# Two uncapped attentions with their projections, norm and closings in one block of interleaved streams, on one Trainium2 core

### Which function is being tuned?

```python
# third layer, second half: 16 heads, D = 16
fused = x @ (Wa * col_scale)                    # q, k, v; part of q and k swapped by use_ra
scores = einsum('bhtd,bhsd->bhts', Qf, Kf) / sqrt(16)
attn = softmax(where(causal, scores, min))
x = layernorm(x + (attn @ V) @ Wp)
# fourth layer, first half: 8 query heads, 1 key/value head, D = 32
q, k, v = x @ q_proj.T, x @ k_proj.T, x @ v_proj.T
q, k = rope(rmsnorm(q)), rope(rmsnorm(k))
x = layernorm(x + softmax(causal(q @ k.T * scale)) @ v @ o_proj.T)
# then the experts of the fourth layer
```

### Which lines change?

All seven stages become generators of one class, `Rear`, that each engine runs in one block without a barrier between them; semaphores alone order the stages. The loop over heads is unrolled in full. Scores and maxima now share one ring of single banks in the order of use (`range(3)`, so three banks in this diff; projections and closings use the same banks), and the scores come in segments of 4 blocks, 9 a head, with 9 exponentials of 512 columns a head in place of 5 of up to 1024. Six tiles of probabilities replace five wider ones. The values are weighted in three bursts of three segments. The norm and rotation work in chunks of tokens (3, 3 and 2 tiles) while the projection goes on. The closings work on pairs of tokens' tiles, take their square roots by halves, and turn X through one bank. In `p2` DVE moves V out of PSUM, and the loads of its weights go out one stage later than before. The transposing bank of the capped attention gets the same bookkeeping, and its division moves one segment earlier.

```diff
-            project_tokens(nc, core, "p2", XT, WS["wa"], ...)
-            attention(nc, core, "a2", QK, V, Y, (ident, identf, negq), D=16, NH=16, ..., U=4)
-            close_layer(nc, core, "c5", X, XT, identf, eps, dense(YT, W["wp"]), light=True, turning=(Y, YT, 4))
...
-                    project_tokens(nc, core, "p3", XT, both("w3"), ..., SQ, xt_loads, fill=ring)
-                    norm_rope(nc, core, "r3", QK, SQ, 9, 32, *ROPE[1], True, 3)
-                attention(nc, core, "a3", QK, V, Y, (ident, identf, negq), D=32, NH=8, ..., U=4)
-                close_layer(nc, core, "c6", X, XT, identf, eps, dense(YT, W["w3o"]), light=True, turning=(Y, YT, 2))
+                behind = Rear(nc, c, core, "rear", X, XT, W, spare, YT, Vh, wa, (wa_sent, 32), both("w3"), ...)
+                with nc.Block() as block:
+                    @block.tensor
+                    def _(pe):
+                        weave(behind.tensor(pe))
...
+class Rear:
+        ring = [c.enter_context(psum(nc, f"{name}_ring{i}", [P, CH], F32)) for i in range(3)]
+        O = c.enter_context(psum(nc, f"{name}_o", [P, CH], F32))
+            p2 = Resident(..., ring + [O], [[(QK, 0, 512)], [(V, 0, C)]], ...)
+            a2 = KeyAttention(..., ring, O, turner, Pb, Vh, ..., D=16, NH=16, k0=256, kper=True, scale=0.25)
+            c5 = TurnedClose(..., [(a2.y_done, 16)], W["wp"], identf, eps, ring, O, turner, ...)
+            p3 = Resident(nc, core, name + "_p3", XT, W3, [(c5.taken, 4)], ring, ..., SQ)
+            n3 = KeyNorm(...)
+        a3 = KeyAttention(..., ring, O, turner, Pb, None, ..., D=32, NH=8, k0=256, kper=False, scale=1.0 / 16.0)
+        c6 = TurnedClose(..., [(a3.y_done, 8)], W["w3o"], identf, eps, ring, O, turner, ...)
+
+class KeyAttention:
+    ROWS, BLOCKS, NS, NPB, AHEAD, INFLIGHT = 96, 4, 9, 6, 3, 4
+    GROUPS = {1: (-1, (6, 7, 8)), 4: (0, (0, 1, 2)), 7: (0, (3, 4, 5))}
+    CHUNKS_AT = (2, 1, 1, 2, 1, 1, 2, 1, 1)
...
+        self.uses = [("max", n, i) for n in range(2) for i in range(self.NC)]
+        for n in range(NH):
+            for s in range(self.NS):
+                self.uses.append(("seg", n, s))
+                self.uses += [("max", n + 2, i) for i in self.chunks_of(n, s)]
+
+    def wait_tile(self, pe, use):
+        k = self.at[use] - len(self.ring)
+        if k >= 0:
+            kind, n, i = self.uses[k]
+            if kind == "seg":
+                pe.wait_ge(self.exp_done, n * self.NS + i + 1)
+            else:
+                pe.wait_ge(self.mx_taken, n * self.NC + i + 1)
...
+        for n in range(NH + 1):
+            for s in range(NS):
+                yield self.step(n, s)
+                if n < NH:
+                    scores(n, s)
+                    for i in self.chunks_of(n, s):
+                        maxima(n + 2, i)
+                if s in self.GROUPS:
+                    d, segs = self.GROUPS[s]
+                    if 0 <= n + d < NH:
+                        weigh(n + d, segs)
+                if s == 2 and n + self.AHEAD < NH:
+                    turn_part(n + self.AHEAD, 0)
+                if s == 3 and n:
+                    turn_out(n - 1)
+                if s == 5 and n + self.AHEAD < NH:
+                    turn_part(n + self.AHEAD, 1)
+                if s == 6 and n + 1 < NH:
+                    turn_maxima(n + 1)
...
+class KeyNorm:
+    CHUNKS = ((0, 3), (3, 6), (6, 8))
...
+class TurnedClose:
+        def turn(j):
+            pe.wait_ge(self.normed, 2 * (j + 1))
+            if j:
+                pe.wait_ge(self.taken, j)
+            for t in (2 * j, 2 * j + 1):
+                for k in range(KC):
+                    a = (t % 2) * C + k * P
+                    last = nc.tensor.transpose(self.bank[:, a:a + P], self.X[:, t, k * P:(k + 1) * P], ...)
+            last.then_inc(self.turned, 1)
```

More of the change, by code:

```diff
@@ L185, in stamps @@
     return lambda x: float(np.interp(x, xs, ys))
[L188 to L239, removed]
@@ L243, in norm_rope @@
[L243 to L305, removed]
@@ L862, in tile_places, with __init__, claim, until @@
     return {t: (x // NG, x % NG) for x, t in enumerate(order)}
+class Turner:
+    def __init__(self, bank):
+        self.bank, self.released = bank, None
+    def claim(self, pe):
+        if self.released:
+            pe.wait_ge(*self.released)
+    def until(self, sem, n):
+        self.released = sem, n
 class Project:
@@ L1050, in __init__ @@
         self.RC = sb("RC", [P, self.NSL, self.NG])
-        self.Pb = [sb(f"P{i}", [P, SEG0 * P]) for i in range(self.NPB)]
-        self.Sp = [x[:, 0:SEG0 * P] for x in banks[0:2]]
-        self.TP = banks[2][:, :].bitcast(BF16)
-        self.TO = banks[2][:, 0:self.NSL * P]
-        self.O = banks[3]
+        self.Pb = [sb(f"P{i}", [P, blocks * P]) for i in range(self.NPB)]
+        self.Sp = [x[:, 0:blocks * P] for x in banks[0:2]]
+        self.TP = turner.bank[:, :].bitcast(BF16)
+        self.TO = turner.bank[:, 0:self.NSL * P]
+        self.O = banks[2]
         self.cast, self.q_stacked, self.k_stacked, self.pool_link = S("cast"), S("q_stacked"), S("k_stacked"), S("pool")
@@ L1281, in tensor @@
                     turn(*after[-1])
[L1282 to L1285 removed]
+                d, segs = self.groups.get(s, (0, ()))
+                if 0 <= n + d < NH:
+                    for x in segs:
+                        weigh(n + d, x)
                 if s == 3 and n:
[L1287 to L1288 removed]
                     turn_out(n - 1)
@@ L1530, in _, with __init__, bank, tensor @@
                     start_loads(sp, loads)
+class Resident:
+    def __init__(self, nc, core, name, XT, W, ready, banks, moves, when, squares=None):
+        S = lambda n: core.sem(f"{name}_{n}")
+        self.nc, self.XT, self.W, self.ready, self.banks, self.moves, self.when, self.squares = (
+            nc, XT, W, ready, banks, moves, when, squares)
+        cols = W[0].shape[2]
+        self.parts = [(a, min(a + 512, cols)) for a in range(0, cols, 512)]
+        self.made = [S(f"made{i}") for i in range(len(self.parts))]
+        self.moved = [S(f"moved{i}") for i in range(len(self.parts))]
+        self.DEEP = len(banks) // len(self.parts)
+    def bank(self, t, i):
+        return self.banks[(t * len(self.parts) + i) % len(self.banks)]
+    def tensor(self, pe):
+        for t in range(NT):
+            yield self.when(t)
+            if t == 0:
+                for w in self.ready:
+                    pe.wait_ge(*w)
+            for i, (a, e) in enumerate(self.parts):
+                if t >= self.DEEP:
+                    pe.wait_ge(self.moved[i], t - self.DEEP + 1)
+                mms = [m for k in range(KC) for m in pairs([x[:, k, t * P:(t + 1) * P] for x in self.XT],
+                                                           [w[:, k, a:e] for w in self.W])]
+                for j, (x, w) in enumerate(mms):
+                    last = self.nc.tensor.matmul(self.bank(t, i)[:, 0:e - a], x, w, start=(j == 0),
+                                                 stop=(j == len(mms) - 1))
+                last.then_inc(self.made[i], 1)
+    def scalar(self, act):
+        nc = self.nc
+        for t in range(NT):
+            yield self.when(t)
+            act.wait_ge(self.made[0], t + 1)
+            src = self.bank(t, 0)
+            if self.squares is not None:
+                nc.scalar.activation(self.squares[:, t, :], src[:, 0:self.squares.shape[2]], ACT.Square)
+            for j, (dst, u, v) in enumerate(self.moves[0]):
+                last = nc.scalar.activation(dst[:, t, :], src[:, u:v], ACT.Copy)
+            last.then_inc(self.moved[0], 1)
+    def vector(self, dve):
+        if len(self.parts) == 1:
+            return
+        for t in range(NT):
+            yield self.when(t)
+            dve.wait_ge(self.made[1], t + 1)
+            (dst, u, v), = self.moves[1]
+            self.nc.vector.tensor_copy(dst[:, t, :], self.bank(t, 1)[:, u:v]).then_inc(self.moved[1], 1)
@@ new lines, with __init__, sums, wide @@
+class TurnedClose:
+    PAIRS = NT // 2
+    def __init__(self, nc, c, core, name, X, XT, Y, YT, places, ready, W, identf, eps, banks, bank, turner, when):
+        S = lambda n: core.sem(f"{name}_{n}")
+        self.nc, self.X, self.XT, self.Y, self.YT, self.ready, self.W = nc, X, XT, Y, YT, ready, W
+        self.identf, self.eps, self.banks, self.bank, self.turner, self.when = identf, eps, banks, bank, turner, when
+        self.at = {t: s * (max(g for _, g in places.values()) + 1) + g for t, (s, g) in places.items()}
+        self.y_turned, self.y_taken, self.made, self.var_done, self.root, self.scaled = (
+            S("y_turned"), S("y_taken"), S("made"), S("var"), S("root"), S("scaled"))
+        self.normed, self.turned, self.high_taken, self.taken, self.link = (
+            S("normed"), S("turned"), S("high_taken"), S("taken"), S("v"))
+        sb = lambda n, shape: c.enter_context(sbuf(nc, f"{name}_{n}", shape, F32))
```

(157 more changed lines are left out.)

1017 lines of the change are left out of this document (496 added, 521 removed).

### Where does the old version spend its time?

One profiled execution on the slowest core, in us unless ns is written; L12 is line 12 of the kernel. 1 busy time (PEld: TensorE's weight loads), 2 busy tenths in 40 slices (PEclk: granted clock), 3 DMA queues, 4 the chain that ended last, 5 costly groups with the idle time before them and its releaser, 6 DMA issues. The chain is left out here.

```text
span 4251.8 us, 80658 instructions
## 1 busy us (share of the span) xinstructions
PE 3450.7 (81%) x30440; PEld 2509.3 (59%) x30546; DVE 2382.5 (56%) x5530; ACT 1960.0 (46%) x3124; POOL 957.8 (23%) x1688
## 2 busy tenths in 40 slices
PE   0678978697997887869898798887889879786998
PEld 0455755475765565547666575564666557555676
DVE  5326558565444566755554545866454364585656
ACT  1684236443665334634367423553446643264431
POOL 2300114223220203321321011323132102143212
PEclk9898989798998798969899889897999879798899
DMA  8001000100211100010120100001012110001012
GB/s 306 12 21 60 6 1 1 53 2 31 76 33 41 60 6 1 1 52 2 53 71 29 63 26 6 2 13 41 1 68 66 46 60 6 1 2 43 1 53 95
DMA packets 52147, 160.29 MB, mean 38 GB/s; under 512 B 7718, under 2 KB 9128, under 8 KB 47176
## 3 DMA queue, kind: packets, MB, share of 16 engines
q1 hardware_dynamic: 51784, 155.41, 10.2%
HBM read 132.71 MB, written 22.68 MB: 37 GB/s over the span
## 5 line engine op out<-in xcount | busy, mean ns | idle before, releaser
L759 DVE TENSOR_REDUCE a_MX<-a_S 128x1 f32<-128x512 f32 (+2 forms) x864 | 445.8, 551 | 79.5 <-PE a_S L576 61.1
L703 ACT ACTIVATE a_P<-a_S 128x1024 f32<-128x1024 f32 (+1 forms) x360 | 333.8, 939 | 301.5 <-PE a_S L549 301.4
L572 PE MATMUL a_S<-a_KT,a_QT 96*128 96x512 bf16 (+2 forms) x864 | 303.0, 362 | 65.4 <-DVE a_MX L759 55.6
L1303 ACT ACTIVATE next_a_P<-next_bank 128x1024 f32<-128x1024 f32 (+1 forms) x240 | 225.3, 939 | 237.8 <-PE next_bank L1231 196.9
L549 PE MATMUL a_S<-a_QT,a_KT 99*128 99x128 bf16 (+6 forms) x1680 | 291.8, 281 | 3.8 <-ACT a_P L703 2.6
L2653 POOL TENSOR_TENSOR h_hl<-h_g,h_hh 128x512 fp32r<-128x512 f32 (+1 forms) x102 | 131.0, 1285 | 453.3 <-DVE h_hh L119 453.3
L1310 ACT ACTIVATE next_a_P<-next_a_P 128x1024 f32<-128x1024 f32 (+1 forms) x240 | 231.4, 966 | 0.0
L612 PE MATMUL a_O<-a_P,a_Vh 128*32 128x128 f32 (+1 forms) x5184 | 225.2, 276 | 3.6 <-POOL a_P L313 1.2
L313 POOL TENSOR_SCALAR_AFFINE_SELECT a_P<-a_P 128x128 f32<-128x128 f32 (+2 forms) x360 | 126.4, 363 | 377.5 <-ACT a_P L703 357.1
L612 PEld LDWEIGHTS a_O<-a_P,a_Vh 128*32 128x32 f32 (+1 forms) x5184 | 182.0, 118 | 24.0 <-issue 11.4
L1255 PE MATMUL next_bank<-next_a_P,next_a_Vh 128*32 128x128 f32 x3456 | 152.0, 292 | 54.2 <-ACT next_a_P L1310 38.2
(11 more groups left out here) (1145 smaller groups left out, 10002.4 us busy)
## 6 DMA issues: line engine op xcount, KB each, us to landing
h_shares<-gates SPq DMA_DIRECT2D x48, 256.0 KB, 4.4
f3uph<-cut_wup_h SPq DMA_DIRECT2D x12, 768.0 KB, 5.6
f3upl<-cut_wup_l SPq DMA_DIRECT2D x12, 768.0 KB, 7.2
f_w0f<-tern_w0f SPq DMA_DIRECT2D x6, 1024.0 KB, 6.7
f3dnh<-cut_wdn_h SPq DMA_DIRECT2D x15, 384.0 KB, 3.4
f3dnl<-cut_wdn_l SPq DMA_DIRECT2D x15, 384.0 KB, 4.0
X<-in_x SPq DMA_DIRECT2D x8, 512.0 KB, 3.7
out_tokens<-X SPq DMA_DIRECT2D x8, 512.0 KB, 2.6
```

Source lines behind the costliest of these rows:

```text
L572: last = nc.tensor.matmul(dst, QT[0:ROWS, u, 0, qb * P:(qb + 1) * P], KT[0:ROWS, u if kper else 0, 0, a * P:e * P], start=True, stop=(e <= ...
L703: nc.scalar.activation(Pb[(u * NS + s) % NPB][:, 0:w], src[:, 0:w], ACT.Exp, scale=50.0 if cap else scale).then_inc(exp_done, 1)
L759: nc.vector.tensor_reduce(MX[:, qb, (a // 4):(a // 4) + 1], S1[(u * NC + ci) % 2][:, 0:(e - a) * P], AX.X, ALU.max).then_inc(mx_taken, 1)
L1303: nc.scalar.activation(self.Pb[g % self.NPB][:, 0:w], self.Sp[g % 2][:, 0:w], ACT.Tanh, scale=0.25 / 50.0).then_inc(self.tanh_done, 1)
```

### How fast was the old version?

| | before |
|---|---|
| device time, median of 3 | 4235.55 us (4234.55 to 4242.62) |
| the profiled execution's own time | 4253.49 us |
| its span in the trace | 4251.8 us |
| PE busy | 3450.7 us (81%) |
| DVE busy | 2382.5 us (56%) |
| ACT busy | 1960.0 us (46%) |
| POOL busy | 957.8 us (23%) |
| row maxima on DVE, all four batches (L759) | 445.8 us, 864 instructions |
| exponentials of both attentions on ACT (L703) | 333.8 us, 360 instructions, 939 ns each |
| weighted values on PE (L612) | 225.2 us, 276 ns each |

### What was expected?

No one engine was taken to bound the changed stages; heads of 32 ran on PE alone. Terms 7+7+8-8+5-4 made 15 us a batch, 60 in all: about 4175 us, between 4095 and 4260.

### Did it help?

New time over old: 1.0415, so slower.

The changed kernel took 4413.24 us (4412.51 to 4419.0, 4 runs) against 4238.31 us before: 1.0415 of it, 95% interval 1.0397 to 1.0433. It is 175 us slower. The profiled execution took 4413.5 us, its span is 4411.8 us. The profiled execution of the kernel before took 4253.49 us, more than its median, so the two traces differ by 160 us only.

What follows compares the result with a forecast made beforehand.

Steps and rivals of the forecast that it cites:

- the price of the ring: Second attention, where PE has no idle time: a score tile also waits for a maximum, costing about 4 us a batch.
- unrolled heads and smaller bursts: First attention: these could give some 5 us a batch.
- PE's side of a steady head: Steady stretches of the attentions: the work of PE and DVE was to stay the same.
- The step about the other side: Heads and closing: three banks for six, 1 us more on each of 24 heads, slower closing, 4285 us; slower had 0.16.
- The closings: Ends of both attentions: X through one bank and roots by halves charged 4 us each, 8 a batch.
- The openings: Starts of both attentions: three banks in place of two, 8 us a batch back for the two.
- Borders and norm: Stage borders and norm: 7 us a batch for six barriers, 7 for a norm whose first chunks run under the projection.

### Why was the prediction wrong?

The prediction was 4175 us, faster by 60 us, within 4095 to 4260 us; the changed kernel took 4413.24 us against 4238.31 us, and the direction was missed.

**The main cause** is the ring of three PSUM banks that scores and maxima share in both attentions. With a fourth bank and nothing else changed the kernel took 4306.88 us, 83 us more than the kernel before beside it (4223.62 us); the changed kernel took 175 us more than it in the first measurement and 191 us more in a second (4416.51 us against 4225.11, on another chip). So the fourth bank is worth about 100 us, more than half of the loss. Six banks gave no more (4308.25 us). With three banks a head of the first attention came every 11.9 us and one of the second every 15.2 us, before it was 10.6 and 13.1, and with four banks 10.5 and 14.3.

**The step that failed: the price of the ring.** The prediction put the shallow ring at 4 us a batch, in the second attention alone since only there PE had no idle time, and gave the first attention 5 us for unrolled heads and smaller bursts. Measured in the traces from the first transposing of keys to the last division by the row sums, the first attention took 21.9 us a batch more than before and the second 10.6. The ring's own part, three banks against four, was 23.5 us in the first and 7.0 in the second: 30.5 us where 4 were put down. The error was to look for an engine with no idle time. The first attention had PE 89% and DVE 86% busy, and here the hand-over between them, more than the work of either, set the time: over both attentions DVE's waits in front of a maximum grew by 2.2 us a head while its work stayed equal. At the end of each head DVE is away for five small instructions, about 1 us, and with a score tile in the third bank there is room for two maxima only.

The Trainium skill (Perfetto Trace Analysis, "Optimization Strategy") says that a gap that repeats on the engine that should be saturated can mean that there isn't enough SBUF or PSUM for the next tile. By that rule the trace agrees: a wait of 0.77 us of PE for a maximum stands at the end of a head, and it is gone with the fourth bank. In three of the four batches together PE stood idle for 60.9 us in front of matmuls of maxima with three banks and for 9.0 with four.

**Taken as unchanged: PE's side of a steady head.** The prediction left the work of PE in the steady stretches the same and gave the new order of instructions no wait. PE had 142 matmuls a head of the first attention in place of 136 and was busy for 10.1 us where it was 9.5 (9.6 with four banks). It waited 0.7 us a head for DVE to copy keys or queries out of the one bank that takes all transposes, where before it waited for nothing there. Its wait for a maximum was 0.9 us a head before and 1.0 with three banks, so the short ring kept an old wait while new ones came on top; the fourth bank took the old one away, and the distance was back at 10.5. In the second attention the wait for the transposing bank is 0.75 us a head, with three, four and six banks alike. That it costs the second attention most of what six banks leave (1.0 us a head) is read from the traces; no run removed it.

**The step about the other side was right in kind and too small.** The prediction named three banks for what had six, with 1 us on each head and a slower closing, as the strongest way to lose, and made it 4285 us. The heads took 1.3 and 2.1 us more in the steady parts, and the end of both attentions and the start of the first lost too. The mechanism was the right one and got the smaller chance.

**The closings were sized too small.** The prediction charged 4 us each for turning X through one bank and for roots by halves. Measured were 5.9 and 6.7 us more than before, and that is after the barriers around them had gone. It also read the closing as running at a clock near 0.5, where its stretch before had 0.99. With six banks in the ring, turning X through three banks in place of one brought some 50 us in all (from 85 to 33 us above the kernel before), which is the second cost. With the ring of three the same edit shortened the closings by 6.0 and 5.0 us in the second batch and by about 41 us in all four, but the time by 3 to 19 us only. In its trace the untouched rest of the batches took 15 to 19 us more, the first of them at a granted clock of 0.899 where the changed kernel had 0.922 and 0.916. Such differences occur without any edit as well: in one execution the second batch of the changed kernel lasted 1078.3 us, the third 1065.2. What lowered the clock is open.

**The openings needed banks too.** The prediction gave 8 us a batch for two openings in which three banks would serve the maxima instead of two. From first turning to the third head's division they took 71.8 and 81.9 us before, 74.8 and 82.2 with three banks, 66.2 and 76.8 with six. So the gain of some 5 us each exists, but only when the ring is not short.

**Borders and norm: right in kind, a quarter of the size where it can be read.** For six barriers 7 us and for a norm under the projection 7 us were put down. From first projection matmul to first turning of the second attention the time fell from 30.5 to 26.6 us, and at the border behind the first projection from 5.0 to 3.7 us, of which the projection itself gave 1.5 back by taking 18.7 us where it took 17.2. That is 3.7 us a batch net (30.5 to 26.6, and 22.2 to 22.4 around the first projection) where 14 were put down. Only half of the barriers stand there; what the ones around the closings gave falls within the closings and can't be told apart from them.

**Left out of the prediction: the price of segments of four.** The last four heads, in which the maxima run out, took 24.8 and 36.8 us before, 32.4 and 44.9 with three banks, and still 29.9 and 43.4 with six. The last two heads, which have no maxima beside them, took 9.6 and 14.9 us before and 12.8 and 18.7 with three, four and six banks alike, so this part has nothing to do with the ring. Nine exponentials of 512 columns take 9 x 0.597 = 5.4 us a head, where five of up to 1024 took 5 x 0.939 = 4.7 us, and the first attention has 24 score matmuls a head where it had 18. That these cause it is argued from the counts and not shown; the later weighting of the values in three bursts could do it too, and no run changed either.

With both repairs, six banks in the ring and X turned through three banks, the kernel is still 0.8% slower than before (ratio 1.0079, 1.0057 to 1.0101). Where that stands is open. The traces can't tell: the profiled execution of the kernel before was one of its longer ones (4253.49 us), and against it the changed stages with both repairs are 2.3 us a batch shorter, not longer. The last heads, which lost 5.1 and 6.6 us a batch, and the wait for the transposing bank are candidates that no run tested.

### What carries over to other kernels?

Where two engines above 85% hand tiles to each other, count the tiles that may stand between them, and what each is away for in one piece, before counting their work: here one PSUM bank was worth about 100 us of 4400. Try unlike tiles in one ring in the order of use; here the same four banks in two private pairs gave nothing. Look also at the banks that the ring leaves alone: here a wait for the transposing bank came in with the new order. A block without barriers gives back only what the barriers cost, here some 4 us a batch where it could be read, and every resource that was cut to fit it in has to be paid from that.

### What did the runs show that was not expected?

- The effect of the ring's depth is a step: three shared banks took 1.0446 of the kernel before (4416.51 us), four 1.0212 (4306.88), six 1.022 (4308.25).
- Four banks in two private pairs took 4420.4 us, no better than three shared ones, and PE then waited 10.2 us in 100 for maxima, where four shared banks left 0.5 us. The kernel before waited 9.5 us there and was the fastest of all.
- An exponential of 512 fp32 columns out of PSUM took 597 ns, before and after, and one of 1024 took 1024 ns before: 0.83 ns a column and 0.17 us fixed. The Trainium skill (ScalarE: Activation LUTs, "Rules for kernel authors") gives about 0.83 ns an element, and about 0.3 us an instruction whose bias is a pointer operand. The first agrees with these traces; these exponentials are given no bias, so the second isn't tested by them, and 0.17 us is what they show.
